# Two layers on 16 graphs: centred weights before the last graph's attention, and the last two attentions by tiles

**Profiler page.** One profiled execution on the slowest core, in us unless ns is written; L12 is line 12 of the kernel. 1 busy time (PEld: TensorE's weight loads), 2 busy tenths in 40 slices (PEclk: granted clock), 3 DMA queues, 4 the chain that ended last, 5 costly groups with the idle time before them and its releaser, 6 DMA issues.

```text
span 429.5 us, 6777 instructions
## 1 busy us (share of the span) xinstructions
PE 410.0 (95%) x1846; PEld 311.8 (73%) x1846; DVE 382.5 (89%) x855; ACT 358.4 (83%) x711; POOL 224.3 (52%) x250
## 2 busy tenths in 40 slices
PE   7999999999999999999999999999999999999682
PEld 5677877787868687787868687787868777776542
DVE  3479898999999999999999999999999989989844
ACT  3565779798989899898989899898989859986975
POOL 3233362619375582919376482919366472744534
PEclk9899999999999999999999999999999999999978
DMA  8473334216052241616052241616043214010002
GB/s 252 141 286 123 107 140 147 99 50 245 27 204 91 109 163 47 246 49 245 26 200 95 89 182 50 246 49 243 29 189 130 73 31 167 24 75 24 3 0 98
DMA packets 15300, 51.49 MB, mean 120 GB/s; under 512 B 1824, under 2 KB 2720, under 8 KB 11296
## 3 DMA queue, kind: packets, MB, share of 16 engines
q1 hardware_dynamic: 14400, 50.34, 32.1%
q10 hardware_dynamic: 864, 0.73, 0.5%
HBM read 46.86 MB, written 4.19 MB: 119 GB/s over the span
## 4 chain that ended last, share of the span: by engine, by line
PE 83%; DVE 7%; issue 3%; POOL 2%; ACT 2%; DMA 2%; SPq 0%; DVEq 0%; POOLq 0%; ACTq 0%
PE p_agg L577 18%; PE p_gat L674 11%; PE p_r L522 5%; PE p_z L522 5%; PE p_r L523 5%; PE p_z L524 5%; PE p_z L523 5%; PE p_r L524 5%; PE p_nat L636 4%; PE p_gat L700 3%; PE p_hn L522 3%; PE p_hn L524 2%; PE p_hn L523 2%; PE p_in L522 2%; PE p_in L524 2%
## 5 line engine op out<-in xcount | busy, mean ns | idle before, releaser
L577 PE MATMUL p_agg<-edge,nat_lo 128*128 128x512 f32 x188 | 75.5, 401 | 0.7 <-issue 0.7
L577 PE MATMUL p_agg<-edge,nat_hi 128*128 128x512 f32 x188 | 73.7, 392 | 0.0
L403 POOL TENSOR_TENSOR x_div<-x,inv_sum 128x512 f32<-128x512 f32 x15 | 15.6, 1041 | 106.8 <-DVE inv_sum L1476 95.4
L428 POOL TENSOR_TENSOR hT_lo<-hT,hT_hi 128x512 fp32r<-128x512 f32 x32 | 43.8, 1369 | 42.1 <-ACT hT_hi L972 42.1
L674 PE MATMUL p_gat<-prob,x_div 128*128 128x512 f32 x120 | 57.0, 620 | 1.9 <-POOL x_div L403 1.9
L1470 DVE CUSTOM_DVE_ANT_0 prob<-prob,off 128x512 f32<-128x512 f32 x64 | 50.5, 799 | 0.1
L1011 ACT ACTIVATE prob<-prob,neg_max 128x512 f32<-128x512 f32 x64 | 46.1, 724 | 0.0
L674 PEld LDWEIGHTS p_gat<-prob,x_div 128*128 128x128 f32 x120 | 23.6, 199 | 26.6 <-issue 23.2
L577 PEld LDWEIGHTS p_agg<-edge,nat_lo 128*128 128x128 f32 x188 | 35.3, 188 | 9.2 <-issue 1.5
L968 ACT ACTIVATE p_in<-p_in,cols 128x512 f32<-128x512 f32 x48 | 31.9, 665 | 12.0 <-DVE p_in L1388 11.6
L393 POOL TENSOR_TENSOR prod<-y,wa_mid 128x1024 f32<-128x1024 f32 x15 | 36.3, 2423 | 10.3 <-DVE y L1423 10.3
(11 more groups left out here) (140 smaller groups left out, 1153.9 us busy)
## 6 DMA issues: line engine op xcount, KB each, us to landing
adjT_in<-in_adjT SPq DMA_DIRECT2D x16, 1024.0 KB, 5.5
adj_in<-in_adj SPq DMA_DIRECT2D x15, 1024.0 KB, 4.8
x_nat<-in_x SPq DMA_DIRECT2D x16, 256.0 KB, 2.6
hT<-in_xT SPq DMA_DIRECT2D x16, 256.0 KB, 2.4
x_res<-in_x SPq DMA_DIRECT2D x16, 256.0 KB, 5.1
out<-out_nat SPq DMA_DIRECT2D x15, 256.0 KB, 4.1
adj_in<-in_adj SPq DMA_DIRECT2D x4, 256.0 KB, 6.9
w_all<-in_weights ACTq DMA_DIRECT2D x2, 192.0 KB, 5.1
```

The source lines that it names most:

```text
L428: nc.gpsimd.tensor_tensor(hT_lo[g % RING][:, :], hT[g % RING][(k + 1) % 2][:, :], hT_hi[g % RING][:, :].bitcast(f32), ALU.subtract).then_i ...
L577: last = nc.tensor.matmul(p_agg[:, :], part[g % RING][:, s * D:(s + 1) * D], edge[g % RING][:, s, :], start=(s == 0 and part is nat_lo), s ...
```

**Starting point.**

| what | before |
|---|---|
| time, median of 3 | 428.9 us |
| profiled execution, its own time | 431.33 us |
| span of the profiled execution | 429.5 us |
| mean granted TensorE clock | 0.985 |
| TensorE busy (share of the span) | 410.0 us (95%) |
| VectorE busy | 382.5 us (89%) |
| ScalarE busy | 358.4 us (83%) |
| GpSimd busy | 224.3 us (52%) |
| chain that ended last | TensorE 83%, VectorE 7%, issue 3%, GpSimd 2%, ScalarE 2%, DMA 2% |

**Task.**

```python
def gated_layers(x, adj):                     # 3 layers, shared gate weights
    h = x
    for i in range(3):
        aggr = A.T @ (h @ weight[i])          # A = (adj != 0)
        r = sigmoid(i_r + h_r); z = sigmoid(i_z + h_z); n = tanh(i_n + r * h_n)
        h = (1 - z) * n + z * h
    return h

def attention(x, adj):
    h = x @ W
    e = leaky_relu(s1[:, None] + s2[None, :], 0.2)     # s1 = h @ a1, s2 = h @ a2
    att = softmax(where(adj > 0, e, -9e15), axis=rows) # each column sums to 1
    return elu(att @ h)

x = layernorm(x + gated_layers(x, adj))
x = layernorm(x + attention(x, adj))
```

**Change tried.** For the last graph (15) the sum x + h stays transposed. It is multiplied at once by W with its column means taken off, and by the two centred score vectors, which stand beside it in one matrix of 130 columns (`w_mid`); the same sum is also turned for the statistics. Each tile's product is scaled by the row's reciprocal root and by the column's inverse sum, and enters the attention product as the moving operand, tile by tile, with the result by rows in two halves. Graph 14's attention is also taken tile by tile, each with its own reciprocal and division, and its score row is spread into the bank of the r gate. Both filler runs of `spin` after the last gated unit are taken out; the one at the start stays. Banks are paired as the new halves need them, the closing tiles of graph 15 use buffers of the gates, and the second normalisation of graph 14 and of both halves is on VectorE. The written orders of TensorE, ScalarE, VectorE, GpSimd and of the loads are new from about graph 8 on: the loops over graphs end earlier and written-out orders take their place. The new orders are shown in part for TensorE, and from the last gated unit on for ScalarE and VectorE.

```diff
...
+        w_mid = sb("w_mid", [P, WA])
+        center = sb("center", [P, P])
+        picked = sb("picked", [P, 2, P])
...
-        ATT_BANK, W_BANK = [p_hn, p_r], [p_z, p_agg]
+        ATT_BANKS, W_BANK = [p_in_both, p_r_nat], [p_z, p_agg]
         HALF = NT // 2
+        last_elu, last_y2, last_out = tz, t1, hn
+        def last_rows(h):
+            return ATT_BANKS[h][:, :].rearrange("p (s n) -> p s n", s=HALF)[:, :, 0:D]
...
+        def row_bank(b):
+            return {B - 1: p_hn, B - 2: p_r}.get(b, p_gat)
...
+                pe.wait_ge(center_made, 1)
+                last = nc.tensor.matmul(p_gat[:, 2 * D:3 * D], center[:, :], w_all[:, GW:GW + D], start=True, stop=True)
...
             def turn_h3(b):
-                pe.wait_ge(h_made, PLACE[b, 2] + 1)
                 nat_free(b, 2)
-                turn(p_nat, hT[b % RING][1]).then_inc(h3_turned, 1)
+                if b == B - 1:
+                    pe.wait_ge(last_xT_added, 1)
+                    source = attention(b).y1[:, :, :].rearrange("p s d -> p (s d)")
+                else:
+                    pe.wait_ge(h_made, PLACE[b, 2] + 1)
+                    source = hT[b % RING][1]
+                turn(p_nat, source).then_inc(h3_turned, 1)
...
+            def attend_tile(b, j):
+                g = attention(b)
+                pe.wait_ge(tile_divided, j + 1)
+                if j == 0:
+                    pe.wait_ge(elu_made, b)
+                last = nc.tensor.matmul(gat_bank(b)[:, :], g.x1_div[:, j, :], g.prob[:, j, :],
+                                        start=(j == 0), stop=(j == NT - 1))
+                if j == NT - 1:
+                    last.then_inc(att_done, 1)
...
+            def times_w_last():
+                pe.wait_ge(last_xT_added, 1)
+                for s in range(NT):
+                    last = nc.tensor.matmul(W_BANK[s // HALF][:, (s % HALF) * WA:(s % HALF + 1) * WA],
+                                            attention(B - 1).y1[:, s, :], w_mid[:, :], start=True, stop=True)
+                last.then_inc(last_times_w, 1)
+            def attend_last_rows(j, h):
                 for s in range(HALF):
+                    i = h * HALF + s
+                    last = nc.tensor.matmul(ATT_BANKS[h][:, s * N:s * N + D], g.prob[:, j, i * P:(i + 1) * P],
+                                            g.x1_div[:, j, :], start=(j == 0), stop=(j == NT - 1))
+                return last
+            def attend_last(j):
+                pe.wait_ge(last_div_made, j + 1)
+                if j == 0:
+                    pe.wait_ge(last_x1_made, 1)
+                    pe.wait_ge(leaky_done, NT * (B - 1))
+                for h in range(2):
+                    attend_last_rows(j, h)
+            def finish_last(h):
+                pe.wait_ge(last_div_made, NT)
+                attend_last_rows(NT - 1, h).then_inc(att_half, 1)
...
-            for t in range(4, 14):
+            for t in range(4, 11):
...
+            message_r(9, 2)
+            hidden_z(9, 2)
+            message_n(9, 2)
+            spread_s1(8)
+            message_z(9, 2)
+            aggregate(10, 1)
...
+            hidden_n(10, 2)
+            aggregate(10, 2)
+            turn_h3(9)
+            hidden_r(10, 2)
+            hidden_z(10, 2)
+            message_r(10, 2)
+            attend(8)
+            turn_h(11, 0)
...
             attend(13)
+            spread_s1(14)
+            times_w(13)
+            times_w_last()
             turn_h3(15)
-            times_w(13)
-            spin(p_in[0], 7)
-            spread_s1(14)
-            spin(p_in[1], 15)
+            attend_tile(14, 0)
             spread_s1(15)
-            attend(14)
+            attend_tile(14, 1)
+            attend_tile(14, 2)
+            attend_tile(14, 3)
             times_w(14)
-            attend_half(0)
-            times_w_half(0)
-            attend_half(1)
-            times_w_half(1)
+            attend_last(0)
+            attend_last(1)
+            attend_last(2)
+            finish_last(0)
+            finish_last(1)
...
+                nc.scalar.activation(w_mid[:, 0:D], p_gat[:, 2 * D:3 * D], ACT.Identity).then_inc(w_mid_made, 1)
...
             gate_z(15, 2)
+            normalize_out(11)
             gate_n(15, 2)
-            normalize_out(11)
             keep_yT(13)
-            elu_min(13)
-            elu_exponent(13)
-            normalize_x1(14)
             leaky(14, 0)
             leaky(14, 1)
             leaky(14, 2)
+            elu_min(13)
+            exp_tile(14, 0)
+            elu_exponent(13)
             leaky(14, 3)
-            exp_tile(14, 0)
+            normalize_x1(14)
             exp_tile(14, 1)
             exp_tile(14, 2)
             exp_tile(14, 3)
-            normalize_x1(15)
+            normalize_out(12)
             leaky(15, 0)
             leaky(15, 1)
             leaky(15, 2)
+            exp_tile(15, 0)
+            keep_yT(14)
+            exp_tile(15, 1)
             leaky(15, 3)
-            exp_tile(15, 0)
-            exp_tile(15, 1)
-            keep_yT(14)
+            elu_min(14)
             exp_tile(15, 2)
+            elu_exponent(14)
             exp_tile(15, 3)
-            elu_min(14)
-            elu_exponent(14)
-            normalize_out(12)
-            keep_yT_half(0)
+            elu_min_half(0)
+            elu_min_half(1)
+            elu_exponent_half(0)
+            elu_exponent_half(1)
             normalize_out(13)
-            elu_min_half(0)
-            elu_exponent_half(0)
-            keep_yT_half(1)
-            elu_min_half(1)
-            elu_exponent_half(1)
-            normalize_out(14)
-            normalize_half(0)
...
+            def invert_sum(b, j):
+                g = attention(b)
+                dve.wait_ge(exp_done, NT * b + j + 1)
+                nc.vector.reciprocal(g.inv_sum[:, j:j + 1], g.col_sum[:, j:j + 1]).then_inc(tile_inverted, 1)
...
+            def divide_tile(b, j):
+                g = attention(b)
+                dve.wait_ge(tile_inverted, j + 1)
+                dve.wait_ge(x1_made, b + 1)
+                nc.vector.tensor_scalar(g.x1_div[:, j, :], g.x1[:, j, :], g.inv_sum[:, j:j + 1], None, ALU.mult)\
+                    .then_inc(tile_divided, 1)
...
+            def normalize_out(b):
+                g = attention(b)
+                dve.wait_ge(out_made, b)
+                dve.wait_ge(y2_made, b + 1)
+                dve.wait_ge(rstd_made[1], b + 1)
+                dve.wait_ge(stored[b % 2], 16 * (b // 2))
+                for s in range(NT):
+                    last = nc.vector.tensor_scalar(g.out_nat[:, s, :], g.y2[:, s, :], g.mv[:, 1, s, 0:1],
+                                                   g.rstd[:, 1, s:s + 1], ALU.subtract, ALU.mult)
+                last.then_inc(out_made, 1)
...
+            def add_last_x():
+                dve.wait_ge(h_made, PLACE[B - 1, 2] + 1)
+                dve.wait_ge(x_res_in[(B - 1) % 2], 16 * ((B - 1) // 2 + 1))
+                dve.wait_ge(x1_made, B - 2)
+                dve.wait_ge(prod_made, B - 2)
+                y1T = attention(B - 1).y1[:, :, :].rearrange("p s d -> p (s d)")
+                nc.vector.tensor_tensor(y1T, hT[(B - 1) % RING][1][:, :],
+                                        x_res[(B - 1) % 2][:, :, :].rearrange("p s d -> p (s d)"), ALU.add)\
+                    .then_inc(last_xT_added, 1)
+            def last_node_stats():
                 g = attention(B - 1)
+                dve.wait_ge(h3_turned, B)
+                for s in range(NT):
+                    last = nc.vector.bn_stats(g.stats[:, 0, s, :], as_nat(p_nat[:, :])[:, s, :])
+                last.then_inc(stats_made[0], 1)
+            def scale_last_dots():
                 g = attention(B - 1)
+                dve.wait_ge(last_times_w, 1)
+                dve.wait_ge(rstd_made[0], B)
+                for h in range(2):
+                    tiles = slice(h * HALF, (h + 1) * HALF)
+                    scores = W_BANK[h][:, 0:HALF * WA].rearrange("p (s c) -> p c s", c=WA)[:, D:WA, :]
+                    last = nc.vector.tensor_tensor(
+                        g.s12[:, :, tiles], scores,
+                        g.rstd[:, 0, tiles].rearrange("p (o s) -> p o s", o=1).broadcast_to([P, 2, HALF]), ALU.mult)
+                last.then_inc(s12_made, 1)
+            def normalize_last_x1():
+                g = attention(B - 1)
+                dve.wait_ge(h3_turned, B)
+                dve.wait_ge(rstd_made[0], B)
+                dve.wait_ge(y2_made, B - 2)
+                for s in range(NT):
+                    last = nc.vector.tensor_scalar(g.x1[:, s, :], as_nat(p_nat[:, :])[:, s, :], g.mv[:, 0, s, 0:1],
+                                                   g.rstd[:, 0, s:s + 1], ALU.subtract, ALU.mult)
+                last.then_inc(last_x1_made, 1)
+            def invert_last_sum(j):
+                g = attention(B - 1)
+                dve.wait_ge(exp_done, NT * (B - 1) + j + 1)
```

(252 more changed lines are left out.)

589 lines of the change are left out of this document (343 added, 246 removed).

**After the run.** New time over old: 0.9941, so faster.

| | before | changed |
|---|---|---|
| time, median | 428.64 us (8 runs) | 425.38 us (8 runs, 423.41 to 428.82) |
| ratio, 95% interval | | 0.9941 (0.9914 to 0.9968) |
| profiled execution, its own time | 431.33 us | 428.82 us |
| span of the profiled execution | 429.5 us | 426.9 us |
| mean granted TensorE clock | 0.985 | 0.982 |

By the ratio the kernel is 0.59% faster, 2.5 us; the two medians lie 3.3 us apart. Both profiled executions are long ones of their kernel, and executions also differ by up to 2.5 us before unit (9, 2) (graph 9, layer 2), up to which all orders are still the same but for what makes `w_mid` near the start. So the traces are compared from a mark, the start of the copy of that unit's sum on ScalarE.

The account below looks back on a forecast made before the run. TensorE was taken to bound the kernel until graph 15's last state (counted as nothing), then ScalarE and VectorE in turn. Gains of 1.5 us before the last exponential and 3 behind it sum to 4.5: 424.4 us, range 421.0 to 427.8.

Parts of the forecast that it names:

- The stretch behind the last exponential: From graph 15's last exponential to the end: weights-first saves 5 us, about 2 given back, net gain 3 us.
- The closing stretch ahead of it: From ScalarE's copy at 395.63 to graph 15's last exponential at 415.45: net gain 1.5 us.
- also at the low clock: Graph 14's attention, tile by tile, runs under the exponentials even at low clock, so ScalarE's 2.71 us wait should go.
- The body: Until graph 15's last state: TensorE full, work only reordered, counted as nothing; possible gain and loss left to the range.
- The first mask ahead of the last state: VectorE masks graph 14's first tile before graph 15's last state, so graph 15's scores start later: 1 us given back.
- The way to a slower kernel: From graph 8, TensorE waits some four times over a microsecond, and the late mask holds the tail: about 431 us; slower 0.09.

**Why the kernel is 2.5 us faster, and where 2 us of the forecast 4.5 went.**

**The cause.** The kernel ends earlier because the path behind the last graph's last exponential is shorter: 14.05 us in the trace before, 9.86 in the trace after. Before, that path held a division of 0.69 us, the attention products of two halves (1.99 and 1.89 us), and for each half a copy and a product with W (0.38 and 0.71 us). Now W is multiplied in ahead, and one inverse (0.16 us), one division (0.41) and the last tile's products (0.71 and 0.61) are left. The gain belongs to the new closing stretch: behind the old orders it took the kernel to 425.79 us, 0.9959 of before, while the new orders with the old closing stretch took 431.52 us, 1.0076. In five kernels with the new path of the last graph, whatever else was changed, the part behind the exponential took 9.86 to 9.95 us; with the old path it took 14.01 and 14.05, and 15.46 where the clock fell under it. Centred weights ahead, tiles, both halves side by side and the last normalisations on VectorE make up that path together and were not tried apart; what each saves is read from the trace. Of these 4.2 us, 1.8 were lost ahead of that exponential in the profiled execution.

**The stretch behind the last exponential** was forecast at 3 us of gain: 5 saved up to the last ELU, about 2 given back because both halves go side by side and graph 14's normalisation stands before them. Measured are 7.22 to 1.99 us up to the start of the last ELU, 3.72 to 5.11 from there to the last normalisation and 3.11 to 2.76 to the end. That is 5.2 saved, 1.4 given back, and 0.35 more at the store: 4.2 us. The mechanism was right and the amount given back too large.

**The closing stretch ahead of it** begins with ScalarE's copy of graph 13's attention product. It was forecast to gain 1.5 us, because graph 14's attention, taken by tiles, would run under ScalarE's exponentials "also at the low clock", and ScalarE's wait of 2.71 us would go, less about 1 us for a mask put ahead of graph 15's last state. This step failed: the stretch took 19.58 us against 19.82, a gain of 0.24. The wait did not go but became two, 1.32 us for graph 15's score row and 1.67 for graph 14's product. The step left out that the same change removes the filler products (products of the identity that only keep TensorE busy). TensorE sat idle for 1.97 us ahead of the last graph's product, the granted clock was 0.50 from 402 to 410 us, which is 1.2 GHz, and three tiles took 4.42 us. With filler put back in these waits alone the clock stayed at 1.00, the tiles took 2.74 us, both waits were gone, the stretch took 16.37 us, and the kernel took 423.79 us, 0.9905 of before against 0.9941. The forecast had the low clock in its rows, as a mean of 0.80 over 400 to 410 us, and called it harmless. In the kernel before it was 0.50 from 406 to 412 us, under most of graph 14's product of 6.65 us, which with more filler took 3.70. In the changed kernel the low clock costs 3.2 us in the two traces and about 1.6 us by the medians.

The Trainium skill, in "TensorE: Matmul & The Clock Gate", section "What's actually happening", says that the chip sets this clock by how busy TensorE has recently been. By that, this case's traces agree: the changed kernel's clock was 1.00 up to 400 us and 0.50 from 402 to 410 us, after the wait of 1.97 us, and with filler in the waits it was 1.00 from 392 to 414 us.

**The tiles of graph 14** pay by the medians: with graph 14 as one block and all else as changed the kernel took 429.06 us, 1.0016 of before. The block took 6.00 us and ScalarE waited 4.37 us for it. That kernel also divides on GpSimd again, in 2.09 us, so the 0.75% is the price of both. Of these 3.2 us the traces show 1.4 in the closing stretch. The two were not compared with the clock held.

**The body**, all that comes before the closing stretch, was counted as nothing, because TensorE is busy throughout and only the order is new. In the trace this failed too: counted from a copy near 249 us, up to which both kernels follow the same order, the closing stretch began 2.0 us later. About 1.2 us of this are of that execution alone; in three other kernels with the new order it began 0.8 to 1.0 us later than in four with the old one (146.9 against 145.9 to 146.1 us behind that copy). With the new order and the old closing stretch the kernel took 431.52 us, 0.76% more than before: graph 15's last state comes 2.3 us later there. With the new closing stretch the order has no measurable price: the old order with it took 425.79 us (0.9959), the new one 425.38 (0.9941), and with filler in both 0.9912 and 0.9905. In those two traces with filler the new order's later start is made up by a closing stretch of 16.37 us against 18.15. The old close turns the last state ahead of graph 13's product with W, and graph 14's score row waits behind that product for its bank; so a late state delays all. The new close spreads graph 14's row into another bank ahead of both, and then graph 14's chain leads and not graph 15's state: with the state 4.5 us earlier TensorE just waited 4.14 us for graph 14's first divided tile. The row's bank and its place were not tried alone.

**The first mask ahead of the last state** was to cost about 1 us. It delays the state by 0.94 us in the trace (the step before the state ends at 398.35, the state's instruction starts at 399.29), but what a late state costs in the new close is shown above: nothing that can be measured. The mask's place alone was not tried.

**The total** came within 1 us of the forecast, 425.38 against 424.4 us, and part of that is luck: in the traces the part behind the exponential gave 1.2 us more than forecast, and all that lies ahead of it lost 1.8 us where 1.5 were to be gained.

**The way to a slower kernel** was TensorE waiting several times for over a microsecond in the new order, together with the late state. Both happened in part: a wait of 1.3 us at one turn, one of 0.9 at another that no other trace of this order has, and a state that is late. With the new closing stretch neither has a price that these runs could measure; the waits were not tried alone.

Left open: why the new order with the old closing stretch costs 3.3 us by the ratio, where the trace to the last exponential shows 1.0, and why the block costs 3.2 where the traces show 1.4. And the 1.8 us lost ahead of the exponential are of a profiled execution that was the longest of its eight; its body lost about 1.1 us more up to unit (15, 2) than the same body did in the kernel with filler (140.29 against 139.16 us behind that same copy).

**What to carry to other kernels.**

Products that only keep TensorE busy belong to the path they protect: when a path is rewritten, see where TensorE waits in the new one, and price every product there at both clocks. A late result costs only if the stretch behind it waits for it, so ask which chain leads after the change, not before; here graph 14's chain did, once its score row no longer stood behind graph 13's product with W for a bank. And an order of work made for one closing stretch can cost in front of another, so the two are judged together.

**What the runs showed that I had not expected.**

A higher clock went with a steadier time: the changed kernel ran from 423.41 to 428.82 us, with granted clocks of 0.996 in the shortest run and 0.982 in the longest, and with filler six runs lay within 0.51 us, at 0.993 to 0.996. It is not a rule: the kernel before with more filler ran at 0.992 to 0.996 and still spread over 2.2 us. And filler can move the fall of the clock instead of removing it: in the kernel before, 11 more products brought the last exponential 2.9 us forward and put a clock of 0.53 (412 to 414 us) under the next products, which took 3.45 us in place of 1.99.
